# Joint pass: edge logits in the third group and edge sums between turns; edge lists, expert weights and residual rows loaded elsewhere

## The edit

In the joint pass VectorE's edge logits of a tile stand in its third group (g == 2) and no longer in the fourth, and TensorE's last three slots of edge sums follow the turns of groups 0, 1 and 2 and no longer 1, 2 and 3. In the key pass GpSimd issues the edge lists of tiles 0 and 1 (SyncE issued tile 1's). In the routing stage the six loads of the experts' first weights follow the loop over tiles. Six residual rows' tiles are loaded at the end of the experts' stage into buffers that the combine goes on using, and the combine's VectorE list adds the next tile's expert rows before it finishes the present tile. The diff, with context cut:

```diff
@@ -44,6 +44,7 @@
...
 HC = DHID // 2
+REST = 6
 ETILES = (2 * N + NEXP * (P - 1)) // P
@@ -839,7 +840,7 @@
...
             b = t % 2
-            arrived = e_in[b] if t else keep["first_in"]
+            arrived = keep["first_in"][t] if t < 2 else e_in[b]
             if t >= 2 and part == 0:
@@ -891,9 +892,6 @@
...
                             store(u - 1)
-                        if merged and t == 0 and quarter == 0:
-                            for part in range(4):
-                                load_edges(sp, 1, part)
                         if merged and t + 2 < NT:
@@ -914,6 +912,8 @@
...
                         load_edges(pool, 0, part)
+                    for part in range(4):
+                        load_edges(pool, 1, part)
                     bound = pool.alloc_register("k_bound")
@@ -1017,10 +1017,10 @@
...
                 def numbers(t):
-                    if t == 0:
-                        act.wait_ge(keep["first_in"], 18 * 16)
+                    if t < 2:
+                        act.wait_ge(keep["first_in"][t], 18 * 16)
                     else:
-                        act.wait_ge(e_in[t % 2], 18 * 16 * ((t + 1) // 2))
+                        act.wait_ge(e_in[t % 2], 18 * 16 * (t // 2))
                     if t:
@@ -1430,7 +1430,7 @@
...
     keep["rows_in_general"] = [s.stack.enter_context(nc.semaphore(f"rows_in_general{n}")) for n in range(2)]
-    keep["first_in"] = s.stack.enter_context(nc.semaphore("first_in"))
+    keep["first_in"] = [s.stack.enter_context(nc.semaphore(f"first_in{b}")) for b in range(2)]
     keep["blk_in"] = s.stack.enter_context(nc.semaphore("blk_in"))
@@ -2013,7 +2013,7 @@
...
     HALF = ((0, 384), (384, D + 1 - 384))
-    SUMMED = ((), (2,), (3,), (4,), (), ())
+    SUMMED = ((2,), (3,), (4,), (), (), ())
     tab = dram["tab2"]
@@ -2375,7 +2375,7 @@
...
                             residual(t - 1, 0)
-                        if merged and t < NT and g == 3:
+                        if merged and t < NT and g == 2:
                             edge_logits(t)
@@ -2579,9 +2579,8 @@
...
                         sp.dma_start(dst_[:, :], io[src_]).then_inc(c_in, 16)
-                if 8 <= t < 8 + KC:
-                    k = t - 8
-                    sp.dma_start(moe["w1"][:, k, :], io["eW1"][k * P:(k + 1) * P, :]).then_inc(w_in, 16)
+            for k in range(KC):
+                sp.dma_start(moe["w1"][:, k, :], io["eW1"][k * P:(k + 1) * P, :]).then_inc(w_in, 16)
             sp.wait_ge(c_in, 16 * CONSTS)
@@ -2863,6 +2862,10 @@
...
                 sp.dma_start(dram["ys"][j * P:(j + 1) * P, :], y[j % YR][:, :]).then_inc(y_out[j % YR], 16)
+                t = j - (ETILES - REST)
+                if t >= 0:
+                    sp.wait_ge(xs_out[t % SR], 16 * (t // SR + 1))
+                    sp.dma_start(moe["rest"][t][:, :], dram["xs"][t * P:(t + 1) * P, :]).then_inc(moe["rest_in"][t], 16)
             for b in range(YR):
@@ -3028,13 +3031,14 @@
...
     R = 4
+    XR = REST
+    x, x_in = moe["rest"], moe["rest_in"]
     with Pool(nc, "o") as s:
-        x = [s.sb(f"x{b}", [P, D]) for b in range(R)]
         g = [[s.sb(f"g{i}{b}", [P, D]) for b in range(R)] for i in range(2)]
-        y = s.sb2("y", [P, D])
+        y = [s.sb(f"y{b}", [P, D]) for b in range(3)]
         gain = s.sb("gain", [P, D])
         st, mv, vps, rstd = s.sb("st", [P, 2, 6]), s.sb("mv", [P, 2]), s.sb("vps", [P, 1]), s.sb("rstd", [P, 1])
-        c_in, x_in, stored = s.sem("c_in"), [s.sem(f"x_in{b}") for b in range(R)], [s.sem(f"stored{b}") for b in range(R)]
+        c_in, stored = s.sem("c_in"), [s.sem(f"stored{b}") for b in range(XR)]
         g_in = [[s.sem(f"g_in{i}{b}") for b in range(R)] for i in range(2)]
@@ -3044,24 +3048,21 @@
...
             def load_x(t):
-                if t >= R:
-                    sp.wait_ge(stored[t % R], 16 * (t // R))
-                sp.dma_start(x[t % R][:, :], dram["xs"][t * P:(t + 1) * P, :]).then_inc(x_in[t % R], 16)
+                sp.wait_ge(stored[t % XR], 16 * (t // XR))
+                sp.dma_start(x[t % XR][:, :], dram["xs"][t * P:(t + 1) * P, :]).then_inc(x_in[t % XR], 16)
...
                 sp.wait_ge(sum_done, t + 1)
-                sp.dma_start(out[t * P:t * P + n, :], x[t % R][0:n, :]).then_inc(stored[t % R], 16)
-
-            load_x(0)
+                sp.dma_start(out[t * P:t * P + n, :], x[t % XR][0:n, :]).then_inc(stored[t % XR], 16)
+
             sp.dma_start(gain[:, :], io["ln_g"].partition_broadcast(P)).then_inc(c_in, 16)
-            load_x(1)
             for t in range(NT):
-                if t + 2 < NT:
-                    load_x(t + 2)
+                if t >= 2 and t + XR - 2 < NT:
+                    load_x(t + XR - 2)
                 store(t)
-            for b in range(R):
-                sp.wait_ge(stored[b], 16 * ((NT - b + R - 1) // R))
+            for b in range(XR):
+                sp.wait_ge(stored[b], 16 * ((NT - b + XR - 1) // XR))
@@ -3084,30 +3085,42 @@
...
                 act.wait_ge(g_in[0][t % R], 16 * (t // R + 1))
-                if t >= 2:
-                    act.wait_ge(sum_done, t - 1)
-                act.activation(y[t % 2][:, :], g[0][t % R][:, :], ACT.Copy, scale=moe["gate"][:, 0, t:t + 1]).then_inc(part_done, 1)
+                if t >= 3:
+                    act.wait_ge(sum_done, t - 2)
+                act.activation(y[t % 3][:, :], g[0][t % R][:, :], ACT.Copy, scale=moe["gate"][:, 0, t:t + 1]).then_inc(part_done, 1)
...
         def _(dve):
-            for t in range(NT):
-                b = t % 2
+            def both(t):
+                b = t % 3
                 dve.wait_ge(part_done, t + 1)
                 dve.wait_ge(g_in[1][t % R], 16 * (t // R + 1))
+                dve.scalar_tensor_tensor(out=y[b][:, :], in0=g[1][t % R][:, :], scalar=moe["gate"][:, 1, t:t + 1], in1=y[b][:, :],
+                                         op0=ALU.mult, op1=ALU.add).then_inc(y_done, 1)
+
+            def result(t):
+                b = t % 3
+                dve.wait_ge(gain_done, t + 1)
+                dve.wait_ge(rstd_done, t + 1)
+                dve.wait_ge(x_in[t % XR], 16 * (t // XR + 1))
+                dve.scalar_tensor_tensor(out=x[t % XR][:, :], in0=y[b][:, :], scalar=rstd[:, 0:1], in1=x[t % XR][:, :], op0=ALU.mult,
+                                         op1=ALU.add).then_inc(sum_done, 1)
+
+            both(0)
+            for t in range(NT):
+                b = t % 3
+                dve.wait_ge(y_done, t + 1)
+                if t:
+                    dve.wait_ge(gain_done, t)
+                layernorm_stats(dve, y[b], st, mv, stats_done, stats_seen, mean_done, t)
                 if t == 0:
                     dve.wait_ge(c_in, 16)
-                dve.scalar_tensor_tensor(out=y[b][:, :], in0=g[1][t % R][:, :], scalar=moe["gate"][:, 1, t:t + 1], in1=y[b][:, :],
-                                         op0=ALU.mult, op1=ALU.add).then_inc(y_done, 1)
-                dve.wait_ge(y_done, t + 1)
-                layernorm_stats(dve, y[b], st, mv, stats_done, stats_seen, mean_done, t)
                 dve.wait_ge(mean_done, t + 1)
...
                                          op1=ALU.mult).then_inc(gain_done, 1)
-                dve.wait_ge(gain_done, t + 1)
-                dve.wait_ge(rstd_done, t + 1)
-                dve.wait_ge(x_in[t % R], 16 * (t // R + 1))
-                dve.scalar_tensor_tensor(out=x[t % R][:, :], in0=y[b][:, :], scalar=rstd[:, 0:1], in1=x[t % R][:, :], op0=ALU.mult,
-                                         op1=ALU.add).then_inc(sum_done, 1)
+                if t + 1 < NT:
+                    both(t + 1)
+                result(t)
@@ -3119,8 +3132,10 @@
...
         phase_route(nc, io, dram, keep, moe)
-        phase_experts(nc, io, dram, keep, moe)
-        phase_combine(nc, io, dram, keep, moe, out)
+        with Pool(nc, "z") as z:
+            moe["rest"], moe["rest_in"] = [z.sb(f"rest{b}", [P, D]) for b in range(REST)], [z.sem(f"rest_in{b}") for b in range(REST)]
+            phase_experts(nc, io, dram, keep, moe)
+            phase_combine(nc, io, dram, keep, moe, out)
```

## What the kernel has to compute

```python
xn = _layernorm(x, axis=-1)
x = x + gnn(xn, edge_index, ...) + mix(xn[None], ...)[0]
x = x + ffn(_layernorm(x, axis=-1)[None], ...)[0]
# gnn, each of two layers (4 heads of 512, then 1 of 768):
e = leaky_relu(al_s[src] + al_d[dst], 0.2)
ex = exp(e - segment_max(e, dst)[dst])
alpha = ex / (segment_sum(ex, dst)[dst] + 1e-16)
out = segment_sum(h[src] * alpha[:, :, None], dst)
# mix, 12 heads of 64, 256 random features:
q_prime = softmax_kernel(q, proj_mat, is_query=True)    # exp(q proj^T - diag - max) + eps
k_prime = softmax_kernel(k, proj_mat, is_query=False)
out = (q_prime @ (k_prime^T @ v)) / (q_prime @ k_sum)   # then w_proj
# ffn: top 2 of 8 experts, 768 -> 192 -> 768, gelu, then layernorm
```

## Baseline

| what | value |
|---|---|
| median of 3 runs | 3555.39 us |
| profiled execution | 3553.84 us, its span 3552.2 us |
| PE / DVE / ACT / POOL busy | 87% / 54% / 32% / 42% |
| joint pass, 2400 to 2800 us | PE busy 371.83 of 400 us, clock 1.00, DMA share 0.93, 326 GB/s |
| joint pass, first and last turn of zmax | 2214.3 and 2913.9 us, 25 of them |
| joint pass, GpSimd gathers | 500, mean 984 ns, 0.30 us idle before most |
| routing, 2940 to 3060 us | PE busy 68.34 of 120 us, DMA share 0.77, 250 GB/s |
| routing, 2980 to 3020 us | DMA share 0.97, 327 GB/s |
| key pass, start | GpSimd issues tile 0's lists 267.4 to 283.0 us, first gather at 292.88 us |
| key pass, first stall | GpSimd idle 10.14 us before its gather at 349.31 us |
| combine, one tile | 5.24 us on VectorE (3417.11 to 3422.36 us) |

### Its profile

How to read it: one execution, slowest core, us unless ns; L and a number is a source line. 1 busy time by engine, 2 the same in 40 slices (tenths; PEclk the granted TensorE clock), 3 DMA queues, 4 the chain that set the end, 5 groups by cost and what they waited for, 6 DMA issues and landing times. The chain is left out here.

```text
span 3552.2 us, 62724 instructions
## 1 busy us (share of the span) xinstructions
PE 3076.0 (87%) x21812; PEld 2515.6 (71%) x21813; DVE 1902.7 (54%) x4387; ACT 1124.5 (32%) x2419; POOL 1504.9 (42%) x1514
## 2 busy tenths in 40 slices
PE   7975999999999699999799995999999995599920
PEld 6974777777777488899799994566666653399920
DVE  3854666666666454444422223666666654633357
ACT  2323344444444243333322121333333322133311
POOL 1335777777777100000000003777777751233346
PEclk9997999999999799999899996999999995599965
DMA  5747888888888455444565656999999966466667
GB/s 182 233 160 234 270 269 268 269 272 271 267 277 266 137 161 148 136 126 134 165 84 88 87 80 216 339 326 330 327 329 327 327 234 214 136 215 240 237 228 249
DMA packets 276407, 786.74 MB, mean 221 GB/s; under 512 B 81806, under 2 KB 94817, under 8 KB 272902
## 3 DMA queue, kind: packets, MB, share of 16 engines
q0 software_dynamic: 97216, 416.71, 35.4%
q1 hardware_dynamic: 178886, 366.15, 35.0%
HBM read 676.48 MB, written 167.42 MB: 238 GB/s over the span
## 5 line engine op out<-in xcount | busy, mean ns | idle before, releaser
L937 POOL DMA_INDIRECT k_rows<-tab,k_pick x576 | 585.8, 1017 | 224.7 <-issue 164.6
L2151 POOL DMA_INDIRECT m_rows<-tab,m_e x500 | 491.9, 984 | 197.6 <-issue 135.6
L1392 PE MATMUL k_num<-k_rows,k_wt 128*32 128x384 f32 (+1 forms) x3200 | 282.0, 492 | 12.7 <-ACT k_wt L1032 12.7
L142 PE MATMUL g_prod<-g_w_hi,g_h_h 128*128 128x384 f32 x768 | 257.6, 335 | 4.0 <-DVE g_h_l L1759 4.0
L143 PE MATMUL g_prod<-g_w_lo,g_h_h 128*128 128x384 f32 x768 | 257.5, 335 | 0.0
L144 PE MATMUL g_prod<-g_w_hi,g_h_l 128*128 128x384 f32 x768 | 257.3, 335 | 0.0
L1654 PE MATMUL f_prod<-f_a_h,f_w_hi 128*128 128x512 f32 (+1 forms) x672 | 253.7, 378 | 2.3 <-DVE f_w_lo L1597 2.3
L1656 PE MATMUL f_prod<-f_a_h,f_w_lo 128*128 128x512 f32 (+1 forms) x672 | 246.4, 367 | 0.0
L1655 PE MATMUL f_prod<-f_a_l,f_w_hi 128*128 128x512 f32 (+1 forms) x672 | 246.2, 366 | 0.0
L1723 POOL MEMSET g_row<- 128x1 f32 x2 | 0.1, 100 | 541.8 <-issue 541.8
L2450 PE MATMUL m_pj<-m_w,m_at 128*128 128x384 f32 x600 | 206.1, 494 | 7.9 <-DVE m_x L2261 7.9
(11 more groups left out here) (365 smaller groups left out, 7590.0 us busy)
## 6 DMA issues: line engine op xcount, KB each, us to landing
agg<-k_outb SPq DMA_DIRECT2D x100, 384.0 KB
f_a_in<-agg SPq DMA_DIRECT2D x100, 384.0 KB, 7.3
g_h<-h SPq DMA_DIRECT2D x25, 1024.0 KB, 12.0
ys<-e_y SPq DMA_DIRECT2D x56, 384.0 KB, 2.6
h<-f_e SPq DMA_DIRECT2D x16, 1024.0 KB, 5.2
tab<-q_xn SPq DMA_DIRECT2D x25, 388.5 KB, 5.6
tab<-g_row SPq DMA_DIRECT2D x25, 385.5 KB, 4.6
m_own<-tab SPq DMA_DIRECT2D x25, 385.5 KB, 9.3
```

The source lines that it names most:

```text
L142: pe.matmul(out, x_hi[k], w_hi[k], start=(k == 0), stop=False)
L937: pool.indirect_dma_start(rows[:, place(u, n), :], None, dram["tab1"], at, bounds_check=bound, oob_is_err=False).then_inc(rows_in[i], 16)
L1392: mm = pe.matmul(num[i][o, 0:n], wt[u % 2][:, v, o], rows[:, place(u, 2 * (half + v) + g), a:a + n], start=(v == 0), stop=(v == 1), tile_p ...
L2151: pool.indirect_dma_start(rows[:, place(h, c) + k, :], None, tab, bass.IndirectOffsetOnAxis(ap=e[h % 4][:, 0, k * SLOTS + c:k * SLOTS + c ...
```

## Forecast, written ahead of the run

The prediction took TensorE to set the joint pass's pace, busy 0.93 of the time at 29.2 us a tile. Its sum was 3555 + 60 (joint pass) - 12 (routing) - 8 (combine) - 5 (key pass) = 3590 us, range 3550 to 3635.

## On the chip

New time over old: 1.0253, so slower.

The changed kernel takes 3643.57 us, the median of 8 runs (3641.16 to 3648.47), against 3554.9 us before: a ratio of 1.0253, 95% interval 1.0242 to 1.0264. The forecast was 3590 us, 3550 to 3635. The direction is right, the size is not: the loss is 89 us where 35 were forecast.

What follows compares the result with a forecast made beforehand.

Steps and rivals of the forecast that it cites:

- That the time ends slower, and by which chain: Joint pass: logits ahead of the fourth group's maxima delay exponentials and dashes by 3.5 us; slower given 0.82.
- The size of the joint pass, 60 us forecast: Joint pass: the projection starts at 19.5 instead of 17.1, 2.4 to 2.6 us a tile more over 24 tiles.
- Lost clock: Joint pass: a 4 us gap in TensorE's work could cost clock and push the time above the sum; no size given.
- The moved sums: Joint pass: edge sums placed between the turns fill TensorE's 0.87 us wait before the second turn.
- GpSimd and the gathers: Joint pass: twenty gathers at 1.25 us and one addition need about 27 us, below TensorE's 29.2 us a tile.
- Routing, 12 us forecast: Routing: six w1 loads, 4.7 MB or 14 us, move to where queues are 5% busy; 12 us taken as gain.
- The combine, 8 us forecast: Combine: the 0.78 us rstd wait goes, then GpSimd limits with 4.6 us of work in 5.24; 8 us over 25 tiles.
- The key pass, 5 us forecast: Key pass: tile 0's gathers start about 6 us later, 23 us of SyncE's queue is freed before a 10 us stall; 5 us net.
- Outside the joint pass together: Routing, combine and key pass: gains of 12, 8 and 5 us set against the joint pass's loss.

## Review

### Why the direction was right and the size was wrong

**The main cause.** In the joint pass TensorE sets the pace, and the change put 5.1 us of VectorE's edge logits ahead of the row maxima of the fourth group. The next dashes on TensorE's list may not start before the exponentials of those maxima, because they overwrite their bank. TensorE therefore stood still for 3.85 us in nearly every tile, and then worked at clock 0.51 for 6.2 us. A tile went from 29.15 to 33.7 us, the stage lost 113 us, the kernel 89. With the two lines of the joint pass put back, and all the rest of the change kept, the kernel took 3529.0 us: the two lines cost 115 us, the rest wins 27. With the gap filled by matmuls that nothing uses, and nothing else altered, the kernel took 3587.4 us, so the low clock makes at least 56 of the 115.

**That the time ends slower, and by which chain: right.** The prediction found the chain of logits, row maxima, exponentials and next dashes from the order of the lists, and put the dashes 3.5 us later after two smaller waits (0.87 and 0.90 us) were gone. The trace has this chain with a gap of 3.85 us, and both smaller waits gone. With the fourth group's maxima put ahead of the logits the dashes no longer waited, and the kernel took 3606.5 us, not 3643.6. It did not come back to the time before because VectorE's copy of an odd group's turned features (m_qpt) stands behind the logits too, and TensorE then waited 2.79 us for that.

**The size of the joint pass, 60 us forecast and 113 measured: wrong, and this is the step that failed.** The sum priced TensorE's work behind the gap at its durations from before, that is at the full clock: 2.4 to 2.6 us a tile. Lost clock was named as a risk but given no price in the sum. Measured, a tile lost 4.6 us. With 20 matmuls that nothing uses put into the gap the clock stayed at 1.00, a tile took 31.5 us and the kernel 3587.4: the chain itself costs at most 2.4 us a tile, about as forecast, and the low clock makes 2.2 us more. The fill held up the dashes by 0.5 us; with that taken into account it is 1.9 us for the chain and 2.7 for the clock. Chain and clock are about half of the loss each. So the term that failed is the price of the work behind the gap: the low clock, put at nothing, made 56 us of the kernel's time (3643.6 - 3587.4). The Trainium skill, "TensorE: Matmul & The Clock Gate", section "HAM oscillation — how this bites in real kernels", describes this pattern: a wait inside each round of a loop lets the engine fall back to half clock, and the next round starts slow every time. The trace agrees: clock 1.00 ahead of the 3.8 us gap, 0.51 behind it.

**The moved sums, taken as a gain of 0.87 us a tile: wrong when looked at alone.** The change put TensorE's last three slots of edge sums one group earlier, to fill a wait. The 0.87 us wait before the second turn did go. But the last slot of sums had run on TensorE while VectorE did the logits. With only the sums moved, and the logits where they were, the wait for zmax grew from 0.90 to 2.36 us, the clock behind it fell to 0.70 (in 17 of 23 tiles it fell), and the kernel took 3576.5 us where it takes 3529.0 without that move. With only the logits moved it took 3598.8. The two lines cost 47 us and 66 to 70 us alone, and 115 together.

**GpSimd and the gathers: rightly left out.** The prediction took TensorE and not GpSimd's gathers as the limit. GpSimd waits longer for TensorE in the kernel after (130.7 us for 52.1, between 2300 and 2900 us), but with the queues' share down from 0.93 to 0.83 it follows and does not lead. VectorE has no wait for gathered rows in the joint pass of either trace.

**Routing, 12 us forecast: about right.** The six loads of the experts' first weights moved behind the loop over tiles, where the queues were 5% busy. From the last sum of the joint pass to the finished list the traces have 168.5 us before, 158.6 after and 158.8 with the joint pass as before: 10 us. The loop over tiles is 11 to 14 us shorter (first to last mean: 96.4 us before, 82.7 after, and 85.2 with the joint pass as before), and some of it is lost around it.

**The combine, 8 us forecast and 15 measured: the bound was right, the sum made of it was not.** The wait of 0.78 us for the inverse root did go. The prediction then let GpSimd bound the stage with 4.6 us of work in 5.24, which is 0.64 us a tile or 16 us in 25 tiles, and yet put down 8 without a reason. A tile took 5.21 us before (3414.3 to 3539.4, 24 steps) and 4.69 after (3514.2 to 3626.7), so 0.52 us a tile is won. GpSimd came close to its bound: it waited for the tiles' means 26.2 us in 25 waits before, and 8.5 us in 16 waits after. The rest of the 15 us lies around the loop.

**The key pass, 5 us forecast: nothing measured.** The first load behind it moves by 0.1 us. GpSimd's first gather comes 6.5 us later (299.35 for 292.88 us), and from 330 to 350 us, where it had its 10 us stall, it is busy 12.6 us and not 8.0; from 350 us on TensorE is as busy in both kernels (34.96 of 36 us). The stall is gone (GpSimd waits 3.6 us at most for TensorE up to 400 us), but what it gave is spent at the start: TensorE's first edge sums come at 323.7 us and not at 315.3, and VectorE's longest wait for gathered rows is 16.6 us and not 10.8.

**Outside the joint pass together: close, with luck.** 25 us were forecast (12, 8 and 5) and 27 measured, in the kernel that kept all but the two lines of the joint pass. The parts are off by up to 7 us each and cancel. They are read from the traces; no run separates routing, combine and key pass.

### What to carry to other kernels

When an operation moves on an in-order engine, list what now stands behind it, follow each of those to the busiest engine, and compare the length of the operation with the work that this engine still has: here 5.1 us of logits, with maxima and exponentials behind them, against some 3 us of matmuls. Price a gap like those measured here on a TensorE that was busy twice: once as the wait, and once as the work behind it at half the clock. Here the second price doubled the loss of the 3.85 us gap, and gaps of 2.3 to 2.5 us paid it in 26 of 46 tiles. Two moves that each remove a wait can still each take away the cover of something else, so time them apart.

### What the runs showed of the hardware that was not expected

- In the kernel before, gaps of 0.9 us in TensorE's work left the granted clock at 1.00 from 2240 to 2900 us, and so did its one gap of 2.40 us:

```profile
2240.86 0.33 PE L2457 MATMUL m_zbank<-keep_ident,m_zmax 128*128 128x128 f32 x1 [2.40 <-DVE m_zmax L2323]
...
2240.80:2246.40 5.60, 5.54 (x26) 3.77 (x26) 4.81 (x16) 2.37 (x6) 4.38 (x5) 1.00 0.98 354
```

- With only the sums moved, gaps of 2.26 to 2.39 us lowered the clock in 17 of 23 tiles (0.70 over 5.6 us behind one of 2.36 us). With only the logits moved, gaps of 2.44 to 2.53 us lowered it in 9 of 23, and the same lengths of 2.45 and 2.52 us are found with and without the loss. Behind 2.79 us it was 0.50 over 2.6 us and 0.72 over the next 5.7, behind 3.8 us 0.51 over 6.2 us. Between 2.26 and 2.53 us the length of the gap alone does not tell.
- Work thrown into the gap paid here: 4.63 us of matmuls a tile that nothing reads made the kernel 56 us faster than the same kernel without them.
